# Mixture-of-experts block: expert units of fixed place, and shared units for the rows beyond 1024

## The chip, the cores and the metric

The kernel runs on one core of one Trainium2 chip. The metric is the device time of one execution in microseconds (us). The engines are named as in the profile: PE (TensorE, matrix multiplies), PEld (its weight loads), DVE (VectorE), ACT (ScalarE), POOL (GpSimd) and SP (SyncE, which here only issues DMAs). SBUF is the on-chip memory of 128 partitions, PSUM the banks that PE writes.

## The reference

Input x is 2 x 2048 tokens of 128 floats; the 4096 tokens are the rows of everything below. With the modulation `sa, ca, ga, sb, cb, gb` from a small matrix product:

```python
h = _layernorm(x) * (1 + ca) + sa
x = x + ga * causal_mean(h)              # uniform causal attention: a running mean over the tokens
h = _layernorm(x) * (1 + cb) + sb        # 4096 x 128
scores = softmax(h @ gate_weight.T).T    # 8 experts x 4096 tokens
vals, idx = top_k(scores.reshape(-1), 8192)        # the 8192 best (expert, token) pairs of all
gate = zeros(8, 4096); gate[idx // 4096, idx % 4096] = vals
y_e = gelu(h @ W1[e] + b1[e]) @ W2[e] + b2[e]      # 128 -> 512 -> 128, tanh gelu
out = sum_e gate[e] * y_e + gelu(h @ Ws1 + bs1) @ Ws2 + bs2
x = x + gb * out
```

The top-k is global, so the number of rows differs from expert to expert. With the inputs that the reference draws, the eight experts get 951, 1006, 992, 1018, 1166, 965, 1160 and 934 rows (computed from the reference on the host).

## The kernel before

Everything is float32; indices and rank sums go through float16. Tokens are handled in NB = 8 blocks of BLK = 512, each of NT = 4 tiles of 128.

- **Front.** Per block: layer norm (DVE statistics, POOL reciprocal roots, ACT scaling), transposes on PE, a running mean as a scan on DVE, second layer norm, logits. The normalised rows go to a DRAM table `rows_scratch` (row of 137 floats: 128 of h, 8 scores, 1 batch flag). SP stores the h part block by block (L304) and the scores of all rows in one DMA, `OWN` (L307).
- **Search.** 30 half steps find the 8192nd best score bit by bit (DVE counts, PE sums over partitions), while PE, ACT and SP run the shared FFN of the eight blocks (`up`, `gelu`, `down`, L1125 to L1169). One step of the loop over `NSTEP` is one 128-column chunk of the hidden layer. The finished shared blocks (`SHO`) are stored to `out` at the steps of `CLOSE_AT` (L310 to L314).
- **Lists.** `ties(K_CUM)` (L710) and `ties(K_DQ)` (L734) rank the chosen rows of each expert and lay all experts' lists one behind the other, each rounded up to whole units of 512 rows. So the expert of a unit is known only on the chip: `EIDI`, and the number of units `USED`, at most NU = 23. For each unit `idx_mask`, `idx_mm` and `idx_count` (L756, L1225, L769) turn ranks into 512 row numbers in `IDXB`; slots without a row point at 512 spare rows.
- **Units.** Unit v: POOL gathers its rows with four indirect DMAs (`gather`, L967), PE transposes them (`xt`), runs the two layers with ACT between (`gelu`, `ye`), transposes back (`yt`), DVE scales with gate and gb (`yo`, L821) and POOL adds the 512 rows into `out` with four accumulating indirect DMAs (`scatter`, L985). SP loads the unit's two weight matrices at the register address of its expert (`load_unit`, L259), DVE copies the expert's biases the same way (`biases`, L808).
- **Order on POOL.** First the gathers of AHEAD = 9 units, then for each unit its scatter followed by the gathers that `gathered(v)` allots to it (two for a while, later four). `scatter(v)` waits for `v_yo` (DVE finished the unit) and for the landing of the scatter before it; the first one waits for the stores of the shared blocks. Units from 16 on stand in `If(used > v)` on every engine. `yo(v)` waits until scatter v-2 has landed, since YO has two buffers. From unit ALONE - 1 = 12 on, a unit's chunks are no longer interleaved with those of the next.
- The expert weights `WU` (four slots) share their memory with the input blocks `X`.

## Time and profile before

| | us |
|---|---|
| median of 3 runs | 354.19 |
| lowest, highest run | 353.0, 357.59 |
| the profiled execution, its own time | 357.44 |
| its span (first to last instruction) | 355.4 |
| outside the span | 2.04 |

| engine | busy, us | share of the span |
|---|---|---|
| PE | 280.0 | 79% |
| POOL | 219.0 | 62% |
| DVE | 171.3 | 48% |
| PEld | 143.9 | 40% |
| ACT | 142.4 | 40% |

A share of busy time is a mean over stages that have different limits; the order of the work is read from the chain that ended last and from the timeline of each engine. In a timeline row the numbers are start and duration in us, then engine, line, operation, written tile, read tiles, shapes and count, and in brackets how long the engine stood idle before it and what ended that. "issue" is time in which the profile shows nothing that was waited for, "remote" an event whose sender it does not know.

### The profile page before, as it was taken

What the parts mean: (1) busy time and instruction counts of PE and PEld (TensorE: products, weight loads), DVE (VectorE), ACT (ScalarE), POOL (GpSimd) and SP (SyncE); (2) the same over time, 40 slices, a digit from 0 to 9 for tenths busy, and PEclk for the clock granted to TensorE, in tenths of its full rate; (3) what the DMA queues carried; (4) which work ended last, traced back from release to release, by engine and by line L of the source; (5) the groups of instructions that cost most, each with busy time, mean ns of one, the idle gap of its engine ahead of it and who ended that gap; (6) DMA issues with size and microseconds to landing.
All of it is one profiled execution on the core that took longest, in us unless ns stands there. A gap on an engine that the chain in (4) does not pass through costs nothing.

```text
span 355.4 us, 4695 instructions
## 1 busy us (share of the span) xinstructions
PE 280.0 (79%) x1039; PEld 143.9 (40%) x1039; DVE 171.3 (48%) x838; ACT 142.4 (40%) x237; POOL 219.0 (62%) x247
## 2 busy tenths in 40 slices
PE   5879768999986967699999999899929297598300
PEld 1657755343443534344544444344313043243100
DVE  2998764667685364556666654453323113202100
ACT  4658966354332223344454544354303033234100
POOL 4666851000045744757887887888878878778661
PEclk9989995899999889999999999999976969969755
DMA  7911220056032735424555545655555455233321
GB/s 194 313 33 32 59 62 0 30 70 8 0 83 70 202 94 128 108 72 89 102 102 97 97 56 89 96 99 102 101 98 92 58 92 103 47 40 38 33 25 14
DMA packets 44495, 28.68 MB, mean 81 GB/s; under 512 B 7784, under 2 KB 40367, under 8 KB 44464
## 3 DMA queue, kind: packets, MB, share of 16 engines
q0 software_dynamic: 12672, 9.78, 21.9%
q1 hardware_dynamic: 31666, 18.52, 20.3%
q8 instruction: 11, 0.18, 0.2%
q14 instruction: 20, 0.16, 0.2%
q10 hardware_dynamic: 126, 0.04, 0.0%
HBM read 18.72 MB, written 9.60 MB: 80 GB/s over the span
## 4 chain that ended last, share of the span: by engine, by line
POOL 35%; PE 21%; issue 18%; DVE 9%; DMA 5%; another core or an unknown queue 4%; ACT 2%; POOLq 1%; SPq 0%; DVEq 0%
POOL out_dram L993 28%; PE U L1135 6%; POOL R L981 6%; PE Y L1168 5%; DMA out_dram<-YO,IDXB 3%; DVE GJ L791 3%; PE Y L1066 2%; DMA XW<-in_L_attn_x_dram 2%; DVE HM L765 1%; PE R1b L1024 1%; PE R L1024 1%; PE LG L1087 1%; DVE ST L512 1%; DMA out_dram<-SHO 1%
## 5 line engine op out<-in xcount | busy, mean ns | idle before, releaser
L993 POOL DMA_INDIRECT out_dram<-YO,IDXB x72 | 113.9, 1582 | 27.3 <-issue 20.7
L981 POOL DMA_INDIRECT R<-rows_scratch,IDXB x72 | 70.1, 973 | 76.7 <-DVE IDXB L806 55.8
L1141 PE MATMUL U<-XT,XW 128*128 128x512 f32 x144 | 79.8, 650 | 6.2 <-issue 3.7
L441 ACT ACTIVATE HF<-U,CB 128x512 f32<-128x512 f32 x72 | 49.5, 687 | 57.4 <-PE U L1141 45.5
L1168 PE MATMUL Y<-HF,XW 128*128 128x512 f32 x144 | 72.4, 598 | 0.0
L844 DVE SCALAR_TENSOR_TENSOR YO<-R1b,GT,GBR 128x128 f32<-128x128 f32 x72 | 20.3, 344 | 93.6 <-DMA out_dram<-YO,IDXB 43.2
L1141 PEld LDWEIGHTS U<-XT,XW 128*128 128x128 f32 x144 | 27.6, 205 | 37.2 <-issue 29.9
L441 ACT ACTIVATE HF<-U,COL 128x512 f32<-128x512 f32 x32 | 21.8, 687 | 47.4 <-PE U L1135 28.9
L1135 PE MATMUL U<-H2F,WS 128*128 128x512 f32 x64 | 38.4, 684 | 0.0
L1168 PE MATMUL Y<-HF,WS 128*128 128x512 f32 x64 | 36.0, 646 | 0.0
L1168 PEld LDWEIGHTS Y<-HF,XW 128*128 128x128 f32 x144 | 26.0, 193 | 24.5 <-issue 24.3
L457 ACT ACTIVATE XT<-R 128x512 f32<-128x512 f32 x18 | 10.7, 597 | 40.7 <-PE R L1024 33.9
L832 DVE SCALAR_TENSOR_TENSOR GBR<-DIF,R,GBC 128x128 f32<-128x128 f32 x72 | 20.5, 345 | 3.5 <-DMA R<-rows_scratch,IDXB 2.0
L1024 PE MATMUL R<-CST,R 128*128 128x128 f32 x76 | 12.7, 293 | 11.7 <-DMA R<-rows_scratch,IDXB 10.6
L466 ACT ACTIVATE YE<-Y,CB 128x512 f32<-128x512 f32 x18 | 12.4, 687 | 20.2 <-PE Y L1168 18.8
L1024 PE MATMUL R1b<-CST,YE 128*128 128x128 f32 x72 | 12.2, 294 | 9.8 <-DVE YO L844 5.9
L791 DVE TENSOR_SCALAR_CACHE_REDUCE GJ<-R,UC 128x128 f32<-128x128 f32 x54 | 18.8, 348 | 1.3
L1237 PE MATMUL R<-DQ,HM 128*128 128x129 f16 x108 | 9.5, 225 | 11.9 <-DVE HM L765 11.8
L1024 PEld LDWEIGHTS R<-CST,R 128*128 128x128 f32 x76 | 9.6, 149 | 19.3 <-DMA R<-rows_scratch,IDXB 11.7
L1024 PEld LDWEIGHTS R1b<-CST,YE 128*128 128x128 f32 x72 | 7.8, 144 | 23.7 <-ACT YE L466 15.4
L1237 PEld LDWEIGHTS R<-DQ,HM 128*128 128x128 f16 x108 | 7.2, 98 | 24.0 <-DVE HM L765 20.2
L1168 PEld LDWEIGHTS Y<-HF,WS 128*128 128x128 f32 x64 | 11.6, 204 | 10.0 <-issue 10.0
(182 smaller groups left out, 353.7 us busy)
## 6 DMA issues: line engine op xcount, KB each, us to landing
XW<-in_L_ffn_W_dram SPq DMA_DIRECT2D x36, 256.0 KB
XW<-in_L_attn_x_dram SPq DMA_DIRECT2D x8, 256.0 KB, 6.2
rows_scratch<-HT SPq DMA_DIRECT2D x8, 256.0 KB, 3.3
out_dram<-SHO SPq DMA_DIRECT2D x8, 256.0 KB
R<-rows_scratch,IDXB POOLq DMA_INDIRECT x72
out_dram<-YO,IDXB POOLq DMA_INDIRECT x72
INV<-in_inv_dram SPq DMA_DIRECT2D x3, 256.0 KB, 5.1
WS<-in_L_ffn_Ws_dram SPq DMA_DIRECT2D x2, 256.0 KB, 5.2
```

The lines of the kernel that those rows point to most:

```text
L441: eng.activation(HF[:, g % RING, :], UB[g % 2][:, :], ACT.Gelu_apprx_tanh, bias=bias).then_inc(M["a_gelu"], 1)
L466: eng.activation(YE[:, v % 2, :], YB[u % 2][:, :], ACT.Identity, bias=CB2[:, v % 3, :]).then_inc(M["a_ye"], 1)
L791: n = step("v_ix", eng.tensor_scalar(GJ[:, :], at, SIG[:, i:i + 1], None, ALU.is_le, ALU.add, accum_out=c0[:, s:s + 1]))
L832: eng.scalar_tensor_tensor(GBR[:, t, :], DIF[:, :], XG[:, r, t, D + E:ROW], GBC[:, 0, :], ALU.mult, ALU.add)
L844: m = eng.scalar_tensor_tensor(YO[:, k, t, :], RB[1][:, t * P:(t + 1) * P], GT4[:, k, t:t + 1], GBR[:, t, :], ALU.mult, ALU.mult)
L981: eng.indirect_dma_start(XG[:, v % XR, s, :], None, rows_dram, bass.IndirectOffsetOnAxis(ap=IDXB[:, v, s:s + 1], axis=0)).then_inc(M[f"ld_ ...
L993: eng.indirect_dma_start(out, bass.IndirectOffsetOnAxis(ap=IDXB[:, v, s:s + 1], axis=0), YO[:, v % 2, s, :], None, compute_op=ALU.add).the ...
L1024: m = eng.transpose(bank[:, t * P:(t + 1) * P], src(t), IDENT)
L1135: eng.matmul(bank[:, :], WS[:, c * P:(c + 1) * P], H2F[:, u * BLK:(u + 1) * BLK], start=True, stop=True).then_inc(M["pe_up"], 1)
L1141: eng.matmul(bank[:, :], WU[:, v % WR, c * P:(c + 1) * P], XT[:, v % 2, :], start=True, stop=True).then_inc(M["pe_up"], 1)
L1168: eng.matmul(bank[:, :], down_weights(g), HF[:, g % RING, :], start=c == 0, stop=c == NC - 1).then_inc(M["pe_dn"], 1)
L1237: m = eng.matmul(o, HM[:, v % 2, ch, s * P:(s + 1) * P], DQ[:, ch, :], start=ch == 0, stop=ch == 1)
```

## The change

- Each expert has two units of its own, v = 2e and 2e + 1, with the first 1024 rows of its list (NS = 16 units). Rows beyond 1024 go in halves of 256 rows, each half of one expert, two halves to a unit ("pair"). The first pair, unit 16, is always run; more pairs stand in nested branches. NMAIN = 17 is the number of units that always run.
- The expert of units 0 to 15 is then a constant: the biases are read in place (`B1`, `B2`), the gate is read from the gathered row, and `EIDI`, `OH` and `USED` are made only for the halves, in a new function `overflow()` on DVE during unit 2, with a second set of ranks (`GTO`, `EQO`, `DQO`, `STO`) turned on PE and ACT during unit 3.
- Weights are packed on the host to 4 KB per partition and expert and loaded with one DMA. Experts 0 to 3 are loaded once `X` is free, in SP's queue ahead of the `OWN` store; expert 4 onward when a slot comes free.
- x, the table and `out` are laid out by partition: token j * 128 + p is row p * 32 + j. A block's part of x or `out` is then 2 KB in one piece per partition, at a distance of 16 KB from partition to partition.
- The scatters of one expert's two units touch different rows, so only those of even units wait for the landing of the two before. The pair waits for both and once more between its halves.
- In unit 16, `up`, `gelu`, `down` and `ye` are run in two halves of 256 columns.

The core of the diff:

```diff
-NU = 2 * NB + E - 1
+CAP = 2 * BLK
+NS = E * CAP // BLK
+HALF = BLK // 2
+NH = (TOPK - 2 * CAP) // HALF
+NU = NS + NH // 2
+NMAIN = NS + 1
 AHEAD = 9
-UMIN = TOPK // BLK
...
-ALONE = UMIN - 3
+ALONE = NMAIN - 4
...
-LOAD_AT = {(H0 + K_IDX) // 2 + 1 + 3 * i: i for i in range(WR)}
-    return min(max(NT * AHEAD + PER_GAP * (v + 1), NT * (v + 4)), NT * NU)
+    return min(max(NT * AHEAD + PER_GAP * (v + 1), NT * (v + 4)), NT * NMAIN)
...
-                eng.dma_start(X[:, b, :, :], src).then_inc(M[f"ld_x{b}"], 16)
+                eng.dma_start(X[:, b, :, :], by_partition(x)[:, b * NT:(b + 1) * NT, :]).then_inc(M[f"ld_x{b}"], 16)
...
+            def load_expert(e):
+                k = e % WR
+                if e < WR:
+                    eng.wait_ge(M["v_x2"], NB)
+                else:
+                    eng.wait_ge(M["pe_up"], NC * (NB + 2 * (e - WR) + 2))
+                    eng.wait_ge(M["pe_dn"], NC * (NB + 2 * (e - WR) + 2))
+                eng.dma_start(WU[:, k, :], wx[e, :, :]).then_inc(M[f"ld_wu{k}"], 16)
+
+            def load_pair(v):
+                eng.wait_ge(M["v_eid"], 4)
+                for h in range(2):
+                    n = 2 * (v - NS) + h
+                    k = slot(v, h)
+                    last = 2 * (E + n - WR) + 1 if n < WR else NS + (n - WR) // 2
+                    eng.wait_ge(M["pe_up"], NC * (NB + last + 1))
+                    eng.wait_ge(M["pe_dn"], NC * (NB + last + 1))
+                    r = eng.value_load(EIDI[0:1, n:n + 1], min_val=0, max_val=E - 1)
+                    eng.dma_start(WU[:, k, :],
+                                  wx[bass.ds(r, 1), :, :].rearrange("a p f -> p (a f)")).then_inc(M[f"ld_wu{k}"], 16)
...
+            for e in range(WR):
+                load_expert(e)
             eng.wait_ge(M["g_own"], 3)
-            eng.dma_start(rows_dram[0:S, D:ROW].rearrange("(t p) e -> p t e", p=P), OWN[:, :, :]).then_inc(M["st_sc"], 16)
+            eng.dma_start(by_partition(rows_dram)[:, :, D:ROW], OWN[:, :, :]).then_inc(M["st_sc"], 16)
...
-                    eng.dma_start(out[b * BLK:(b + 1) * BLK, :].rearrange("(t p) c -> p t c", p=P),
+                    eng.dma_start(by_partition(out)[:, b * NT:(b + 1) * NT, :],
+                if c == 2 and v >= 2 and v % 2 == 0 and v // 2 + WR - 1 < E:
+                    load_expert(v // 2 + WR - 1)
+                if c == 2 and v == NS - 4:
+                    load_pair(NS)
+            eng.wait_ge(M["v_used"], 1)
+            used = eng.value_load(USED[0:1, 0:1], min_val=NMAIN, max_val=NU)
+            pair(NMAIN)
...
-                if u >= NB:
-                    eng.wait_ge(M["v_cb1"], u - NB + 1)
-                eng.activation(HF[:, g % RING, :], UB[g % 2][:, :], ACT.Gelu_apprx_tanh,
-                               bias=bias).then_inc(M["a_gelu"], 1)
+                if v < NS:
+                    at = (E if u < NB else v // 2) * NC + c
+                    eng.activation(HF[:, g % RING, :], UB[g % 2][:, :], ACT.Gelu_apprx_tanh,
+                                   bias=B1[:, at:at + 1]).then_inc(M["a_gelu"], 1)
+                    return
...
+                for h in range(2):
+                    m = eng.activation(HF[:, g % RING, h * HALF:(h + 1) * HALF], UB[g % 2][:, h * HALF:(h + 1) * HALF],
+                                       ACT.Gelu_apprx_tanh, bias=CB1[:, v % 2, h, c:c + 1])
+                m.then_inc(M["a_gelu"], 1)
...
-                    eng.activation(DQ[:, :, 0:P], RB[2][:, 0:256].rearrange("p (k q) -> p k q", k=2),
-                                   ACT.Copy).then_inc(M["a_dq"], 1)
+                    eng.wait_ge(M["ld_uc"], 32)
+                    for ch in range(2):
+                        m = eng.activation(DQ[:, ch, 0:P], RB[2][:, ch * P:(ch + 1) * P], ACT.Identity,
+                                           bias=JUMP[:, ch:ch + 1])
+                    m.then_inc(M["a_dq"], 1)
+                    eng.wait_ge(M["pe_ov"], 1)
+                    eng.activation(DQO[:, :, 0:P], RB[2][:, 0:256].rearrange("p (k q) -> p k q", k=2),
+                                   ACT.Copy).then_inc(M["a_dqo"], 1)
...
+                    n = step("v_ds", eng.tensor_tensor_scan(CX[:, 1:256], TOT[:, 0:255], RM[:, 1:256], 0.0, ALU.add,
+                                                            ALU.mult))
...
+                    eng.tensor_scalar(GT, CX, float(CAP), None, ALU.min).then_inc(M["v_dq"], 1)
+                    eng.scalar_tensor_tensor(EQ, CX, float(CAP), CUM, ALU.min, ALU.add).then_inc(M["v_dq"], 1)
+
+                    eng.scalar_tensor_tensor(EQO, CX, -float(CAP), CUM, ALU.add, ALU.add).then_inc(M["v_ov"], 1)
+                    eng.scalar_tensor_tensor(OVER, by_expert(CX)[:, :, NB * NT - 1], -float(CAP),
+                                             by_expert(TOT)[:, :, NB * NT - 1], ALU.add,
+                                             ALU.add).then_inc(M["v_ov"], 1)
...
-                                                                      k=2)[:, :, 0]).then_inc(M["v_stc"], 1)
+                    eng.wait_ge(M["ld_uc"], 32)
+                    eng.tensor_tensor(STC[:, :], LG[:, 0:256].rearrange("p (k q) -> p k q", k=2)[:, :, 0], START,
+                                      ALU.add).then_inc(M["v_stc"], 1)
...
+            def overflow():
+
+                eng.wait_ge(M["v_ov"], 2)
+                n = step("v_ov", eng.tensor_scalar(UTI[:, 0, :], OVER, 0.0, float(HALF - 1), ALU.max, ALU.add))
+                eng.wait_ge(M["v_ov"], n)
+                n = step("v_ov", eng.tensor_scalar(UTI[:, 1, :], UTI[:, 0, :], 8, None, ALU.logical_shift_right))
...
+                eng.wait_ge(M["v_ov"], n)
+                off = BASE.unsqueeze(2).to_broadcast([P, E, NB * NT])
+                n = step("v_ov", eng.scalar_tensor_tensor(by_expert(EQO), by_expert(EQO), 0.0, off, ALU.max, ALU.add))
+                n = step("v_ov", eng.tensor_tensor(by_expert(GTO), by_expert(GTO), off, ALU.add))
...
+                    eng.wait_ge(M["a_ye"], v - 1)
+                for h in range(2):
+                    n = 2 * (v - NS) + h
...
+                    gate = XG[:, r, t, D + v // 2:D + v // 2 + 1] if v < NS else GT4[:, k, t:t + 1]
+                    m = eng.scalar_tensor_tensor(YO[:, k, t, :], RB[1][:, t * P:(t + 1) * P], gate,
+                                                 GBR[:, t, :], ALU.mult, ALU.mult)
+                m.then_inc(M["v_yo"], 1)
...
+            def landed(v, tiles=NT):
+                eng.wait_ge(M[f"st_sc{v % 2}"], 64 * (v // 2) + 16 * tiles)
 
             def scatter(v):
                 eng.wait_ge(M["v_yo"], v + 1)
-                if v:
-                    eng.wait_ge(M[f"st_sc{(v - 1) % 2}"], 64 * ((v - 1) // 2 + 1))
-                else:
+                if v == 0:
                     eng.wait_ge(M["st_out0"], 16 * (NB // 2))
                     eng.wait_ge(M["st_out1"], 16 * (NB // 2))
+                elif v >= NS or v % 2 == 0:
+                    landed(v - 2)
+                    landed(v - 1)
                 for s in range(NT):
+                    if v >= NS and s == NT // 2:
+                        landed(v, s)
                     eng.indirect_dma_start(
                         out, bass.IndirectOffsetOnAxis(ap=IDXB[:, v, s:s + 1], axis=0), YO[:, v % 2, s, :], None,
                         compute_op=ALU.add).then_inc(M[f"st_sc{v % 2}"], 16)
 
+                    eng.drain()
+                    landed(v)
...
+            for v in range(NMAIN):
+                scatter(v)
+                for q in range(gathered(v - 1), gathered(v)):
+                    gather(q // NT, q % NT)
             eng.wait_ge(M["v_used"], 1)
-            used = eng.value_load(USED[0:1, 0:1], min_val=UMIN, max_val=NU)
-            unit(0)
+            used = eng.value_load(USED[0:1, 0:1], min_val=NMAIN, max_val=NU)
+            pair(NMAIN)
+            eng.drain()
+            landed(NMAIN - 2)
+            landed(NMAIN - 1)
...
+    given["L0_attn_x"] = _np.ascontiguousarray(
+        given["L0_attn_x"].reshape(NB * NT, P, D).transpose(1, 0, 2)).reshape(S, D)
+
+    def packed(first, second):
+        e = first.shape[0]
+        turned = second.reshape(e, NC, P, D).transpose(0, 2, 1, 3).reshape(e, P, NC * D)
+        return _np.ascontiguousarray(_np.concatenate([first, turned], axis=2))
```

## Rows read from the trace of the kernel before

**Rows 1.** The page, shares of the chain that ended last, by engine.
```profile
POOL 35%; PE 21%; issue 18%; DVE 9%; DMA 5%; another core or an unknown queue 4%; ACT 2%; POOLq 1%; SPq 0%; DVEq 0%
```

**Rows 2.** The page, groups: count, busy us, mean ns of one, idle before.
```profile
L993 POOL DMA_INDIRECT out_dram<-YO,IDXB x72 | 113.9, 1582 | 27.3 <-issue 20.7
L441 ACT ACTIVATE HF<-U,CB 128x512 f32<-128x512 f32 x72 | 49.5, 687 | 57.4 <-PE U L1141 45.5
L1168 PE MATMUL Y<-HF,XW 128*128 128x512 f32 x144 | 72.4, 598 | 0.0
```

**Rows 3.** Timeline of POOL, last gathers of the head and the first scatter.
```profile
154.99 0.95 POOL L981 DMA_INDIRECT R<-rows_scratch,IDXB  x1 [2.95 <-DVE IDXB L806]
...
158.74 0.95 POOL L981 DMA_INDIRECT R<-rows_scratch,IDXB  x1 [0.30 <-DMA out_dram<-SHO]
161.13 1.63 POOL L993 DMA_INDIRECT out_dram<-YO,IDXB  x1 [1.44 <-DVE YO L844]
...
168.67 1.02 POOL L981 DMA_INDIRECT R<-rows_scratch,IDXB  x1 [0.30 <-issue]
```

**Rows 4.** Timeline of POOL, first scatters of units 12, 14 to 17, and the last.
```profile
283.04 1.62 POOL L993 DMA_INDIRECT out_dram<-YO,IDXB  x1 [0.30 <-issue]
...
308.34 1.62 POOL L993 DMA_INDIRECT out_dram<-YO,IDXB  x1 [0.31 <-issue]
...
321.01 1.62 POOL L993 DMA_INDIRECT out_dram<-YO,IDXB  x1 [0.30 <-issue]
...
330.93 1.55 POOL L993 DMA_INDIRECT out_dram<-YO,IDXB  x1 [2.43 <-DMA out_dram<-YO,IDXB]
...
340.50 1.55 POOL L993 DMA_INDIRECT out_dram<-YO,IDXB  x1 [2.45 <-DMA out_dram<-YO,IDXB]
...
346.08 1.55 POOL L993 DMA_INDIRECT out_dram<-YO,IDXB  x1 [0.30 <-issue]
```

**Rows 5.** The chain that ended last, between units 15 and 16: start, us, what.
```profile
326.94 3.21 DMA out_dram<-YO,IDXB
...
330.20 0.73 issue
```

**Rows 6.** Timeline of DVE, the scaling of units 0, 2 and 16.
```profile
159.72 1.13 DVE L844 SCALAR_TENSOR_TENSOR YO<-R1b,GT,GBR 128x128 f32<-128x128 f32 x4 [1.99 <-PE R1b L1024]
...
176.51 1.13 DVE L844 SCALAR_TENSOR_TENSOR YO<-R1b,GT,GBR 128x128 f32<-128x128 f32 x4 [2.14 <-PE R1b L1024]
...
322.71 1.13 DVE L844 SCALAR_TENSOR_TENSOR YO<-R1b,GT,GBR 128x128 f32<-128x128 f32 x4 [11.53 <-issue]
```

**Rows 7.** Timeline of all engines: biases on DVE, and the gelu of unit 0.
```profile
143.23 0.17 DVE L816 COPY CB<-COL 128x4 f32 x1 [1.01 <-issue]
...
143.52 0.69 ACT L441 ACTIVATE HF<-U,CB 128x512 f32<-128x512 f32 x1 [2.75 <-DVE CB L816]
```

**Rows 8.** Waits between 95 and 165 us: total us, times, longest us.
```profile
DVE CNB L781 <- remote: 15.8, 4, 4.5
```

**Rows 9.** Timeline of DVE, the third of these four waits.
```profile
139.36 0.16 DVE L781 TENSOR_TENSOR CNB<-PADM,R 128x3 f32<-128x3 f32 x1 [4.47 <-remote]
```

**Rows 10.** Timeline, all engines: end of the ranking.
```profile
97.44 0.38 PE L1210 MATMUL LG<-CST,TK 128*128 128x128 f32 x2
...
98.76 0.39 ACT L485 ACTIVATE DQ<-R 128x256 f16<-128x256 f32 x1 [1.28 <-PE R L1218]
```

**Rows 11.** Timelines of SP and POOL: the OWN store and the first gather.
```profile
76.13 0.51 SPq L307 DMA_DIRECT2D rows_scratch<-OWN  x1
...
101.66 1.23 POOL L981 DMA_INDIRECT R<-rows_scratch,IDXB  x1 [42.08 <-DVE IDXB L806]
```

**Rows 12.** The page: GB/s in 40 slices; a DMA's KB and median us to landing.
```profile
GB/s 194 313 33 32 59 62 0 30 70 8 0 83 70 202 94 128 108 72 89 102 102 97 97 56 89 96 99 102 101 98 92 58 92 103 47 40 38 33 25 14
...
rows_scratch<-OWN SPq DMA_DIRECT2D x1, 144.0 KB, 11.9
```

**Rows 13.** The chain that ended last, its first transfer: start, us, what.
```profile
2.65 6.04 DMA XW<-in_L_attn_x_dram
```

More of the change, by code:

```diff
@@ L277, in sync, with pair @@
+            def pair(v):
+                with eng.If(used > v):
+                    load_pair(v)
+                    if v + 1 < NU:
+                        pair(v + 1)
             eng.dma_start(IROW, inv[0:1, 0:BLK]).then_inc(M["ld_irow"], 16)
@@ L474, in scalar @@
                 if g is not None:
-                    with when(eng, g // NC - NB, used):
-                        gelu(g)
+                    gelu(g)
                 if s in ROWS_AT:
@@ L848, in half_step, with pair @@
+            def pair(v):
+                with eng.If(used > v):
+                    idx_mask(v)
+                    idx_count(v)
+                    biases(v)
+                    yo(v)
+                    if v + 1 < NU:
+                        pair(v + 1)
             def half_step(h):
@@ L868, in vector @@
                     if c == 0:
-                        if v + 1 < NU:
-                            biases(v + 1)
-                        if v >= 1 and v + AHEAD - 1 < NU:
+                        if v >= 1 and v + AHEAD - 1 < NMAIN:
                             idx_mask(v + AHEAD - 1)
+                    elif c == 1:
+                        if v == EXTRA:
+                            overflow()
+                        elif v == EXTRA + 1:
+                            starts()
+                        elif v == NS - 2:
+                            biases(NS)
                     elif c == NC + LAG - 1:
@@ L877, in vector @@
                             yo(v - 1)
-                        if v >= 1 and v + AHEAD - 1 < NU:
+                        if v >= 1 and v + AHEAD - 1 < NMAIN:
                             idx_count(v + AHEAD - 1)
+            eng.wait_ge(M["v_used"], 1)
+            used = eng.value_load(USED[0:1, 0:1], min_val=NMAIN, max_val=NU)
+            pair(NMAIN)
         def gpsimd(eng):
@@ new lines, in gather @@
+                if s == 0 or (v == 0 and s == NT // 2):
+                    eng.wait_ge(M["v_idx"], listed(v, s))
+                if s == 0:
+                    if v >= XR:
+                        eng.wait_ge(M["v_yo"], v - XR + 1)
+                        eng.wait_ge(M["pe_xt"], v - XR + 1)
+                    else:
+                        eng.wait_ge(M["st_sc"], 16)
+                        for k in range(NHT):
+                            eng.wait_ge(M[f"st_ht{k}"], 16 * len(range(k, NB, NHT)))
+                        eng.wait_ge(M["st_z"], 80)
@@ new lines, in xt @@
+            def xt(v):
+                eng.wait_ge(M[f"ld_xg{v % XR}"], 64 * (v // XR + 1))
+                if v:
+                    eng.wait_ge(M["a_xh"], v)
+                else:
+                    eng.wait_ge(M["v_ov"], 2)
+                transposes(RB[0], lambda t: XG[:, v % XR, t, 0:D]).then_inc(M["pe_xt"], 1)
+            def yt(v):
+                eng.wait_ge(M["a_ye"], v + 1)
+                if v:
+                    eng.wait_ge(M["v_yo"], v)
+                else:
+                    eng.wait_ge(M["v_out"], NB)
+                transposes(RB[1], lambda t: YE[:, v % 2, t * P:(t + 1) * P]).then_inc(M["pe_yt"], 1)
@@ L1259, in half_step, with pair @@
+            def pair(v):
+                with eng.If(used > v):
+                    idx_mm(v)
+                    xt(v)
+                    for c in range(NC):
+                        up(GS0 + NC * v + c)
+                    for c in range(NC):
+                        down(GS0 + NC * v + c)
+                    yt(v)
+                    if v + 1 < NU:
+                        pair(v + 1)
             def half_step(h):
@@ L1284, in tensor @@
                 if v >= 0:
-                    if c == 1 and v >= 1 and v + AHEAD - 1 < NU:
+                    if c == 0 and v == EXTRA + 1:
+                        overflow()
+                    if c == 1 and v >= 1 and v + AHEAD - 1 < NMAIN:
                         idx_mm(v + AHEAD - 1)
@@ L1290, in tensor @@
                     if g is not None and g >= GS0:
-                        with when(eng, g // NC - NB, used):
-                            down(g)
+                        down(g)
                     if c == 2 and v + 1 < ALONE:
```

551 lines of the change are left out of this document (279 added, 272 removed).

## Prediction

> **What bounds the kernel now.** I read the chain that ended last first: POOL holds 35% of it, more than any other engine [rows 1], although its busy share is below PE's. The page's groups say with what: 72 accumulating scatters of 1.58 us, four to a unit, so 18 units ran [rows 2]. That agrees with the row counts of the reference: 951, 1006, 992, 1018, 1166, 965, 1160 and 934 rows need 2+2+2+2+3+2+3+2 = 18 units of 512. POOL's timeline then splits the time after the search in two. From the first scatter, T0 = 161.13 [rows 3], the scatters follow one another almost without idle time: unit 12 begins at 283.04 [rows 4], (283.04 - 161.13) / 12 = 10.16 us a unit. PE, DVE and ACT are not the limit there: while they run free, DVE scales unit 0 at 159.72 and unit 2 at 176.51, one every 8.4 us [rows 6]. So after T0 only POOL's instructions and its waits count. Before T0 it is otherwise: POOL waits for row lists (2.95 us before the gathers of unit 8), and the first scatter waits 1.44 us for DVE's first scaled unit [rows 3], which comes from the interleaved work of PE, ACT and DVE. In that stretch DVE stands still four times for 15.8 us in all until an event whose sender the profile does not know [rows 8], 4.47 us the third time [rows 9].
>
> **After T0: the sum.** Six of the eight experts stay at two units; the overflows are 1166 - 1024 = 142 and 1160 - 1024 = 136 rows, one half of 256 each, so one pair: 17 units, and no branch is taken. I keep POOL's durations.
> - Units 0 to 13 keep their four scatters and their gathers (36 ahead, 2 a unit through unit 11, 4 in units 12 and 13; 68 in all). Their length stays 308.34 - 161.13 = 147.21 us [rows 4].
> - In its slot unit 14 also gathered the rows of unit 17, which is gone. Its slot shrinks from 321.01 - 308.34 = 12.67 to the bare four scatters, 168.67 - 161.13 = 7.54 [rows 3, 4]: -5.13.
> - The units at the end, before: 15 took 330.93 - 321.01 = 9.92, 16 took 340.50 - 330.93 = 9.57, and 17 to the end of the span 355.4 - 340.50 = 14.90, together 34.39. After: unit 16 still waits until unit 15 has landed, but stands in no branch; between landing (326.94 + 3.21 = 330.15) and scatter passed 0.78 us, 0.73 of it "issue" [rows 5], against a usual gap of 0.30 [rows 3], so 9.92 - 0.48 = 9.44. Then unit 16 to the end, 14.90, plus the new wait between its halves: 2.45 [rows 4] in place of a gap of 0.30, +2.15. Together 26.49: -7.90.
> - The landing waits taken from odd units give nothing in the middle: no scatter of units 12 or 14 was late [rows 4], its gap is the usual 0.30.
> - Unit 16 in halves is slower to compute. The scaling of unit 16 began at 322.71 [rows 6], 14.37 after the scatters of unit 14 (308.34). A 256-wide ACT instruction takes 0.39 [rows 10] against 0.687 for 512 [rows 2], so each pair of halves costs about 0.1 more, five pairs 0.5; the second half of `down` is all run after the last gelu, four chunks of half the columns at two products each, 8 x 0.598 / 2 = 2.4 by the mean [rows 2], where one whole chunk took 1.2: +1.2. So the unit is scaled 14.37 + 1.13 + 1.7 = 17.2 after unit 14 begins and can be scattered at 17.5, while POOL is there at 7.54 + 9.44 = 16.98: +0.5. Between 0 and 2.
> - The end: one more nested branch and drain fell in the 14.90. I take 0; it may give up to 1.5.
> Sum after T0: -5.13 - 7.90 + 0.5 = -12.5.
>
> **Before T0.** What is moved and what hides it:
> - Biases. DVE's register load and copies are gone: 1.01 us of "issue" ahead of the copy, and ACT's gelu of unit 0 waited 2.75 us for it [rows 7]. After it PE, ACT, the last lists and DVE's scaling all follow in order, so most of this shows in T0. The end of the last gathers allows it: their lists come out of the same chain, and POOL had 2.95 us of idle time there. I take -2.5; between 0 and -3.5.
> - Ranking. Some DVE steps go, but PE begins its transposes at 97.44 with no idle time before [rows 10], so nothing is gained; ACT writes `DQ` in two pieces rather than one of 0.39 us. 0, between -0.5 and +0.5.
> - The new `overflow()` puts some fifteen DVE instructions into unit 2, between 0.16 us for a narrow one [rows 9] and 0.4 for 256 columns (ACT's 0.39, [rows 10]), an estimated 4 us, and six PE instructions, two to 0.38 us [rows 10], into unit 3. DVE scales unit 2 at 176.51 + 1.13 = 177.64 [rows 6], while POOL comes to it at 161.13 + 2 x 10.16 = 181.45: 3.8 us of cover, growing by 1.7 a unit, beside the bias copies that are gone. 0; if the cover failed, 1 us once.
> - Weights. They are now in place early; before, no gelu or product waited for one on the chain. But in SP's queue four loads of 512 KB stand ahead of the `OWN` store, which was issued at 76.13 [rows 11] and took 11.9 us [rows 12]. Four issues cost about 2 us, 2 MB at 313 GB/s [rows 12] 6.7: `OWN` lands at about 76.1 + 2 + 6.7 + 11.9 = 96.7. The first gather waits for it and began at 101.66 [rows 11]. 5 us of cover: 0, at most +3.
> - x in pieces of 2 KB: the first block that the chain waits for took 6.04 us [rows 13] while the slice moved 313 GB/s [rows 12], so the bytes ahead of it count more than the piece. 0, between -1 and +2.
> Sum before T0: -2.5. Altogether -15.0.
>
> **The rivals.**
> 1. The four unknown stalls [rows 8, 9] go. Their cause is not in the profile. For it: the stretch in which they fall also carries the stores of the shared blocks, which now have a quarter of the pieces, and weight loads, which now come earlier. Against: the gathers, and the order of PE, ACT and DVE, stay. If all go, POOL's 36 gathers become the limit: (158.74 - 154.99) / 3 = 1.25 us apiece [rows 3], 45.0 from 101.66 [rows 11], T0 about 147.2, 13.9 earlier instead of 2.5. Altogether -26.4: 328.
> 2. Transfers to and from `out` and x slow down, since partitions now lie 16 KB apart. The landing of a scatter, 3.21 us [rows 5], stands on the path three times at the end (before unit 16, between its halves, after it), and from about 4.5 us on also before each of the six even units 2 to 12, since the last scatter of unit 0 starts at 168.67 - 1.86 = 166.81 [rows 3] and the next unit at 161.13 + 10.16 = 171.29. With a landing L: 3 (L - 3.21) + 6 (L - 4.5). At L = 4.2 this is 3 us and 342; from L = 5.8 on it exceeds 15.0 and the kernel is slower than before; at 6.5 it is 22, about 361. For it speaks only the distance; against it that a scatter's 128 rows of 512 bytes were already scattered over a tile, and that its time is mostly issue (1.55 of 3.21).
> The Trainium skill (DMA: Bandwidth & Descriptors, Latency and other measured facts) reports that copies whose partitions lie a large power of two apart lose rate, the more the larger the distance, and that padding restores it. No row here has such a distance yet; 16 KB is far below the distances that it lists, so by it the mild case, L about 4.2 and 342, is nearer than the slower one.
> 3. The first gather waits for `OWN`. Each us of its landing past 101.7 moves POOL's head; the idle time that POOL has anyway absorbs some 3 us (2.95 before the gathers of unit 8, [rows 3]). With 10 us of delay beyond that point: 339 + 7 = 346.
> 4. The change does not do what it says: a second pair, if there were three halves. Gather, compute and scatter would follow one another, about 25 us, giving 364. The counts leave 114 and 120 rows of room in the halves.
>
> **How the numbers follow.** The profiled execution took 357.44, its span plus 2.04; the sum makes it 357.4 - 15.0 = 342.4. The median of the runs, 354.19, lies 3.25 lower; the same sum gives 339.2. The forecast, stalls kept, 339 (335 to 343): 0.52. Rival 1, wholly or in part, 326 to 334: 0.27. Rival 2 in its mild form or rival 3, 342 to 351: 0.14, of which 0.04 above 347. Rival 2 in its strong form: 0.05, of which 0.04 above 361. Rival 4: 0.02. Range 327 to 346. About 2% is what runs of this kernel can tell from no change, their spread being 353.0 to 357.59; 2% is 347.1 and 361.3. Faster 0.52 + 0.27 + 0.10 = 0.89, same 0.04 + 0.01 = 0.05, slower 0.04 + 0.02 = 0.06.
>
> **What would show it.** 68 scatters and 68 gathers on POOL; slot 14 of 7.5 us; a wait of about 2.4 us before unit 16 and one inside it; T0 near 158.6; no ACT wait for bias copies in unit 0; `OWN` landed before the first gather; DVE's "remote" waits still there (rival 1: gone, gathers back to back from 101 to 147). The prediction is wrong if a scatter's landing is not near 3.2, if POOL's pace of 10.16 changes, or if T0 moves otherwise than by 1 to 4 us.

## The result, and the profile after

The changed kernel takes 345.51 us (median; 339.92 to 347.13) against 354.84 (353.0 to 357.59) before. The ratio of the two is 0.9645, interval 0.9589 to 0.9701; it is formed from the runs within 1.5% of each kernel's fastest, so it lies below the 0.974 of the medians. The forecast was 339.0, range 327 to 346. The profiled execution took 347.83, its span 345.8: 9.6 less than the one before, where the sum said 15.0.

The page of the changed kernel: the shares of the chain that ended last, and the two groups of POOL (busy us, mean ns | idle before).

```profile
POOL 46%; issue 21%; PE 19%; DVE 4%; DMA 3%; ACT 2%; POOLq 1%; SPq 0%; DVEq 0%
...
L1092 POOL DMA_INDIRECT out_dram<-YO,IDXB x68 | 107.5, 1582 | 30.7 <-issue 23.4
L1074 POOL DMA_INDIRECT R<-rows_scratch,IDXB x68 | 66.3, 974 | 74.5 <-DVE IDXB L879 55.0
```

68 scatters at the duration of [rows 2], so 17 units, and POOL's share of the chain is up from 35% [rows 1] to 46%. POOL's timeline: the first gather of each run ahead of the first scatter, that scatter, then the first scatters of units 14, 15 and 16, the second half of unit 16 and the last one.

```profile
101.38 1.23 POOL L1074 DMA_INDIRECT R<-rows_scratch,IDXB  x1 [42.30 <-DVE IDXB L879]
...
121.08 0.95 POOL L1074 DMA_INDIRECT R<-rows_scratch,IDXB  x1 [4.54 <-DVE IDXB L879]
...
134.82 0.94 POOL L1074 DMA_INDIRECT R<-rows_scratch,IDXB  x1 [4.04 <-DVE IDXB L879]
...
148.64 0.94 POOL L1074 DMA_INDIRECT R<-rows_scratch,IDXB  x1 [4.13 <-DVE IDXB L879]
...
163.42 1.63 POOL L1092 DMA_INDIRECT out_dram<-YO,IDXB  x1 [5.07 <-DVE YO L923]
...
311.36 1.62 POOL L1092 DMA_INDIRECT out_dram<-YO,IDXB  x1 [0.31 <-issue]
...
319.00 1.55 POOL L1092 DMA_INDIRECT out_dram<-YO,IDXB  x1 [0.30 <-issue]
...
329.36 1.55 POOL L1092 DMA_INDIRECT out_dram<-YO,IDXB  x1 [3.23 <-issue]
...
334.68 1.55 POOL L1092 DMA_INDIRECT out_dram<-YO,IDXB  x1 [1.91 <-DMA out_dram<-YO,IDXB]
336.54 1.55 POOL L1092 DMA_INDIRECT out_dram<-YO,IDXB  x1 [0.30 <-issue]
```

Against [rows 3, 4] the time splits at the first scatter, T0:

| stretch | before | foretold | after |
|---|---|---|---|
| start to T0 | 161.13 | 158.6 | 163.42 |
| units 0 to 13 | 147.21 | 147.2 | 147.94 |
| slot of unit 14 | 12.67 | 7.54 | 7.64 |
| unit 15 to unit 16 | 9.92 | 9.44 + 0.5 | 10.36 |
| from unit 16 to the end (before: units 16 and 17) | 24.47 | 17.05 | 16.44 |
| T0 to the end | 194.27 | 181.7 | 182.38 |

The stretch behind T0 came to -11.9 for -12.5. The miss is ahead of it: T0 moved by +2.3 in place of -2.5, and the scatter waited 5.07 us for DVE's first scaled unit, where it had waited 1.44 [rows 3]. Waits of DVE and ACT between 95 and 165 us (in total, times, longest):

```profile
DVE CNB L853 <- remote: 13.3, 3, 4.5
...
ACT HF L464 <- remote: 9.9, 3, 4.1
...
DVE SHO L731 <- remote: 2.1, 1, 2.1
```

The unknown stalls of [rows 8] are still there, 15.4 us of DVE for 15.8. One of them, all engines, in the run of eight gathers that began at 121.08:

```profile
128.28 0.51 PE L1375 MATMUL R<-DQ,HM 128*128 128x129 f16 x6
...
128.63 0.28 PE L1375 MATMUL LG<-DQ,HM 128*128 128x129 f16 x2
...
128.74 1.07 PE L1236 MATMUL U<-H2F,WS 128*128 128x512 f32 x2
...
129.84 0.94 POOL L1074 DMA_INDIRECT R<-rows_scratch,IDXB  x1 [0.30 <-issue]
...
132.34 0.16 DVE L853 TENSOR_TENSOR CNB<-PADM,R 128x3 f32<-128x3 f32 x1 [4.37 <-remote]
132.38 0.69 ACT L464 ACTIVATE HF<-U,COL 128x512 f32<-128x512 f32 x1 [4.08 <-remote]
```

By the profile's model of its ends PE is through with a list's product at 128.91 and with a chunk of `up` at 129.81, yet DVE, which waits for the one, and ACT, which waits for the other, both go on at 132.3, some 1.5 us after the eighth gather ended (130.78). The semaphore events that the same trace keeps show that it is the signals that are late, and not the products: for five groups of products in a row, which end by the profile between 128.91 and 131.97, PE's signals are all recorded between 132.32 and 132.51, in the order of the products. Three of the five groups are products of 512 columns, two to a group, at some 1.02 us a group; they cannot all have been made in those 0.2 us. Before, the same four runs ended at 111.67, 123.87, 137.71 and 152.04 and DVE went on at 111.70, 125.53, 139.36 [rows 9] and 152.51. The gathers of two lists stand back to back, hold up the next two lists, and so the next eight gathers stand back to back too: a cycle of 13.8 us (121.08, 134.82, 148.64; before 114.17, 128.00, 141.83). After the change the cycle lies half a period (6.9 us) later; which part of the change moved it is not shown. One resumption does not fit so simply: the first run has twelve gathers after the change (101.38 to 116.54), and DVE's wait of 2.1 us ended within it, at 112.87.

### The profile page after: what moved, and what is told of

Same layout as the page of the kernel before. It is cut to its first block, busy times and chain, and to the rows that moved or that the text cites. A ratio compares the mean times of both kernels' runs of the same rounds, so it can differ in the third digit from the quotient of the medians.

```text
span 345.8 us, 4085 instructions
## 1 busy us (share of the span) xinstructions
PE 271.7 (79%) x1033; PEld 144.8 (42%) x1033; DVE 158.6 (46%) x758; ACT 139.1 (40%) x238; POOL 209.2 (61%) x242
## 4 chain that ended last, share of the span: by engine, by line
POOL 46%; issue 21%; PE 19%; DVE 4%; DMA 3%; ACT 2%; POOLq 1%; SPq 0%; DVEq 0%
POOL out_dram L1092 28%; POOL R L1074 17%; PE U L1236 6%; PE Y L1278 5%; DMA out_dram<-YO,IDXB 2%; PE Y L1167 2%; PE R L1125 1%; PE LG L1188 1%; DVE ST L560 1%; PE U L1125 1%; ACT H2F L400 1%; DMA XW<-in_L_attn_x_dram 1%; PE R1b L1125 1%; PE Y L1134 1%; POOLq L1115 1%
## 5 line engine op out<-in xcount | busy, mean ns | idle before, releaser
L1092 POOL DMA_INDIRECT out_dram<-YO,IDXB x68 | 107.5, 1582 | 30.7 <-issue 23.4
L1074 POOL DMA_INDIRECT R<-rows_scratch,IDXB x68 | 66.3, 974 | 74.5 <-DVE IDXB L879 55.0
L464 ACT ACTIVATE HF<-U,COL 128x512 f32<-128x512 f32 x96 | 65.9, 687 | 100.8 <-PE U L1243 45.1
L1243 PE MATMUL U<-XT,XW 128*128 128x512 f32 x128 | 68.7, 628 | 2.9 <-issue 2.9
L1282 PE MATMUL Y<-HF,XW 128*128 128x512 f32 x128 | 65.5, 604 | 0.0
L923 DVE SCALAR_TENSOR_TENSOR YO<-R1b,R,GBR 128x128 f32<-128x128 f32 x64 | 18.0, 344 | 92.2 <-DMA out_dram<-YO,IDXB 53.5
L1243 PEld LDWEIGHTS U<-XT,XW 128*128 128x128 f32 x128 | 24.3, 202 | 28.7 <-issue 25.2
L1282 PEld LDWEIGHTS Y<-HF,XW 128*128 128x128 f32 x128 | 22.8, 193 | 19.6 <-issue 19.6
L493 ACT ACTIVATE YE<-Y,COL 128x512 f32<-128x512 f32 x16 | 11.0, 687 | 13.1 <-PE Y L1282 13.1
L703 DVE TENSOR_SCALAR_CACHE_REDUCE TK<-SCT,TI 128x256 f32<-128x256 f32 x30 | 14.4, 479 | 1.1
```

Of the source, the lines that this page charges most:

```text
L464: eng.activation(HF[:, g % RING, :], UB[g % 2][:, :], ACT.Gelu_apprx_tanh, bias=B1[:, at:at + 1]).then_inc(M["a_gelu"], 1)
L923: m = eng.scalar_tensor_tensor(YO[:, k, t, :], RB[1][:, t * P:(t + 1) * P], gate, GBR[:, t, :], ALU.mult, ALU.mult)
L1074: eng.indirect_dma_start(XG[:, v % XR, s, :], None, rows_dram, bass.IndirectOffsetOnAxis(ap=IDXB[:, v, s:s + 1], axis=0)).then_inc(M[f"ld_ ...
L1092: eng.indirect_dma_start(out, bass.IndirectOffsetOnAxis(ap=IDXB[:, v, s:s + 1], axis=0), YO[:, v % 2, s, :], None, compute_op=ALU.add).the ...
L1243: eng.matmul(bank[:, :], weights(v, 0, c, 0), XT[:, v % 2, :], start=True, stop=True).then_inc(M["pe_up"], 1)
L1282: eng.matmul(bank[:, :], weights(v, 0, c, 1), HF[:, g % RING, :], start=c == 0, stop=c == NC - 1).then_inc(M["pe_dn"], 1)
```

## The experiments

Theory A: long runs of gathers on POOL hold up what PE signals to DVE and ACT, and this swallowed the saving ahead of T0. Rival B: the stores of the shared blocks, or a rhythm of PE's own program. F is the start of the first gather. It lay between 97.3 and 101.9 from run to run, even where all edits come behind it (only experiment 2 puts it off on purpose), so distances from F are compared. F goes with the clock that PE was granted over the first 97 us: 97.3 at a mean of 0.98 (5, 7, 8), 99.7 to 100.0 at 0.95 (1, 3, 10), and 101.3 to 101.9 at 0.93 (both first profiles, 4, 9, 11). The exception is 6, with 99.4 at 0.98. The clock was not varied by itself.

**1. Pauses.** Ahead of the gathers of units 1 to 8:

```diff
+if s == 0 and 0 < v < AHEAD:
+    eng.wait_ge(M[f"ld_xg{v - 1}"], 64)
```

> The changed kernel, but before the gathers of each of units 1 to 8 POOL waits until the rows of the unit before have landed, so that no more than four gathers follow one another ahead of the first scatter. Theory A (long runs of gathers on POOL hold up what PE signals to DVE and ACT; the saving of 2.5 us ahead of the first scatter was swallowed by these stalls): no wait of DVE for an unknown sender over 1 us between 95 and 165 (now 13.3 us in three and 2.1 us in one), lists every 4.75 us as between the first two (101.27, 106.01), but POOL itself then needs 36 x 1.25 us of gathers and eight pauses of some 2 us from 101.4, so the first scatter is no earlier than about 162 and the time stays at 343 to 348. Theory B (the stores of the shared blocks, or PE's program by its own rhythm of 13.8 us, cause the stalls): the waits stay, 13 to 16 us, and with the pauses on top the first scatter comes at 165 to 175, the time 347 to 357.

Measured: 346.87 us. POOL's first gather, the first one after a pause and the first scatter:

```profile
99.72 1.23 POOL L1076 DMA_INDIRECT R<-rows_scratch,IDXB  x1 [41.93 <-DVE IDXB L879]
...
107.10 0.94 POOL L1076 DMA_INDIRECT R<-rows_scratch,IDXB  x1 [2.35 <-issue]
...
162.73 1.63 POOL L1094 DMA_INDIRECT out_dram<-YO,IDXB  x1 [0.30 <-issue]
```

All that DVE waited for between 95 and 165 us:

```profile
DVE CNB L853 <- PE LG L1377: 10.0, 8, 2.4
DVE YO L923 <- PE R1b L1127: 4.0, 2, 3.7
DVE STO L825 <- PE R L1358: 1.1, 1, 1.1
DVE STC L777 <- PE LG L1334: 1.0, 1, 1.0
DVE CNB L853 <- issue: 0.7, 1, 0.7
DVE SHO L731 <- PE R1b L1127: 0.3, 1, 0.3
```

No unknown sender is left. DVE began to scale unit 0 at 143.06, 43.3 us after F; in the changed kernel it was 60.6. That the time stays is the pauses: POOL reaches the scatter at 162.73 by itself (0.30 of idle time before it). As A says. The instruction queues moved six packets between 98 and 160 us here and six in the changed kernel, so the number of instruction fetches does not make the stalls; experiment 2 speaks against late fetches too.

**2. All lists ahead of the gathers.**

```diff
+if v == 0 and s == 0:
+    eng.wait_ge(M["v_idx"], listed(6, 0))
```

> The changed kernel, but POOL starts its first gather only when the list of unit 6 is made, so seven lists are made with no gather beside them and 28 gathers then stand in one run. Theory A (runs of gathers cause the stalls): no wait for an unknown sender among lists 0 to 6, which come 4.75 us apart, the seventh at about 101.3 + 6 x 4.75 = 130 (now 148.6 for the gathers of unit 7); then stalls inside the long run of gathers, and the first scatter at 130 + 36 x 1.25 = 175 or later, the time 357 or more. Theory B (stores of the shared blocks, or PE's own rhythm): the waits of some 4 us stand every 13.8 us with no gather beside them, the seventh list comes at about 142, the first scatter at 187 or later, the time 369 or more.

Measured: 365.92 us. The lists of units 1 and 6 on DVE, and DVE's resumptions in the run of gathers:

```profile
103.00 0.16 DVE L879 TENSOR_TENSOR IDXB<-CNB 128x4 uint32<-128x4 f32 x1
...
125.00 0.16 DVE L879 TENSOR_TENSOR IDXB<-CNB 128x4 uint32<-128x4 f32 x1
...
149.37 0.69 DVE L731 TENSOR_TENSOR SHO<-R1b,X 128x512 f32<-128x512 f32 x1 [7.90 <-remote]
...
170.37 0.16 DVE L853 TENSOR_TENSOR CNB<-PADM,R 128x3 f32<-128x3 f32 x1 [19.79 <-remote]
```

With no gather beside them the lists come every 4.4 us and nothing stalls: against B, by which the cycle goes on. Then 32 gathers run from 126.07 to 166.1, and DVE stands for 7.9 and 19.8 us. (It stands for 12.9 us ahead of these two; there PE itself waited 7.6 us for the rows of unit 0.) The instruction queues moved no packet between 148 and 173 us, so no late fetch ended the stall of 19.8 us. Six signals of PE whose products end by the profile between 151.7 and 156.3 are all recorded between 170.34 and 171.27. PE starves with DVE and ACT; its first product after the run:

```profile
171.85 2.05 PE L1245 MATMUL U<-XT,XW 128*128 128x512 f32 x2 [15.52 <-issue]
```

The first scatter came at 181.90.

**3. Stores of six shared blocks left out.**

```diff
-eng.dma_start(by_partition(out)[:, b * NT:(b + 1) * NT, :], ...)
+if b >= NB - 2:
+    eng.dma_start(by_partition(out)[:, b * NT:(b + 1) * NT, :], ...)
...
-if b >= 2:
-    eng.wait_ge(M[f"st_out{b % 2}"], 16 * (b // 2))    # DVE, ahead of SHO
```

> The changed kernel without six of the eight stores of the shared expert's blocks (only the last two are stored; the output lacks the others). Theory A (runs of gathers): the waits for an unknown sender stay at 13 to 16 us, the first scatter at 160 to 165, the time 340 to 348. Theory B1 (these stores cause the stalls): the waits vanish until the last two stores, the first scatter comes at about 163.4 - 13 = 150, the time is about 332.

Measured: 345.79 us, first scatter at 161.46. Waits between 95 and 165:

```profile
ACT HF L465 <- remote: 16.3, 5, 5.7
DVE SHO L730 <- remote: 6.3, 2, 3.5
DVE CNB L852 <- remote: 2.7, 1, 2.7
```

DVE lost less (9.0, below the 13 to 16 expected), ACT more (16.3 for 9.9); the stalls stay, and T0 - F is 61.4 (62.0 with the stores). These stores are not the cause.

**4 and 11. Shorter pauses.** One clear of 128x512 ahead of each of units 1 to 8, or two:

```diff
+if s == 0 and 0 < v < AHEAD:
+    eng.memset(SPARE[:, v, :], 0.0)        # 4; in 11 two of them
```

> The changed kernel, but POOL clears a spare tile of 128x512 (0.52 us where POOL clears ZERO at the start) before the gathers of each of units 1 to 8, so that a run of gathers is broken by a pause of about 0.8 us without a wait for any transfer. Theory A in the form that it is the unbroken issue of gathers on POOL: the waits for an unknown sender vanish, the first scatter comes at 101.4 + 36 x 1.25 + 8 x 0.8 = 153, the time is about 335. Theory A in the form that it is the gathers' transfers under way, which so short a pause does not drain: waits of 10 us and more stay, the first scatter at 160 to 168, the time 342 to 350. Theory B (stores or PE's own rhythm): the same as the second form.

> The changed kernel with two clears of 128x512 (1.4 us) in place of one ahead of the gathers of each of units 1 to 8. Theory A2: as in the run with 28 gathers ahead one short wait at most (2.5 us there), between the 7.3 us or so with one clear and none with 2.05 us; the first scatter 36 x 1.25 + 8 x 1.4 = 56.2 us after the first gather, or up to 2.5 us later, the time 337 to 342. Rival (the number of instructions between gathers counts, not the length of the pause): waits as with one clear, the first scatter 57 us or more after the first gather.

Measured: 340.58 us with one clear (ratio to the kernel before 0.9542, 0.9493 to 0.9591), 338.24 with two (0.9531, 0.9449 to 0.9613). With one, DVE's waits for an unknown sender are halved (7.3 us, T0 56.7 after F), which is neither of the two forms of A that were expected:

```profile
DVE CNB L854 <- remote: 5.9, 2, 3.0
...
DVE SHO L732 <- remote: 1.4, 2, 0.7
```

With two there is none, and POOL runs from the first gather to the first scatter without one wait for a list:

```profile
101.94 1.23 POOL L1078 DMA_INDIRECT R<-rows_scratch,IDXB  x1 [42.29 <-DVE IDXB L880]
...
106.97 1.01 POOL L1068 MEMSET SPARE<- 128x512 f32 x2
...
112.96 1.01 POOL L1068 MEMSET SPARE<- 128x512 f32 x2
...
154.93 1.77 POOL L1096 DMA_INDIRECT out_dram<-YO,IDXB  x1 [0.30 <-issue]
```

A unit takes 5.99 us (112.96 - 106.97) in place of 5.0, so the pause costs 1.0, less than the 1.4 expected, and T0 is 53.0 after F.

**5. The kernel before, with the pauses of 1.** The same two lines there.

> The kernel before with the pause of the first experiment (POOL waits for the landing of the unit before, units 1 to 8). It measures the term that missed, with the stalls taken away. In the changed kernel with this pause DVE began to scale unit 0 at 143.06, 43.3 us after the first gather (99.72). Theory A with the prediction's term (the bias copies for each unit cost 2.5 us on the path to unit 0, hidden in the changed kernel by the shifted stalls): here no wait for an unknown sender either, and unit 0 is scaled 45.8 us after the first gather. Rival (the bias copies never cost anything, and the term was wrong in itself): 43.3 us. The first scatter is set by POOL's pauses in both, about 63 us after the first gather; time 353 to 359, no gain over the kernel before.

Measured: 359.2 us, no unknown sender; unit 0 is scaled at 144.06, 46.7 after F (97.37). So without stalls the kernel before needs 3.4 us more than the changed one (43.3). With them it needs 2.6 less (58.1 [rows 6, 11] against 60.6; against 58.7 and 58.3 in experiments 9 and 7, 0.6 and 0.2 less).

**12. The bias copies alone put back**, beside the pauses of 1: DVE reads the expert's number and copies, ACT waits.

```diff
+r = eng.value_load(EU[0:1, v:v + 1], min_val=0, max_val=E - 1)
+eng.tensor_copy(CBM1[:, v % 2, :], ...)    # row r of B1; the same for B2
...
+    eng.wait_ge(M["v_cm1"], v + 1)         # ACT, ahead of gelu
```

> The changed kernel with the pause of the first experiment, and with the bias copies of the kernel before put back for the sixteen fixed units (DVE reads the expert's number and copies both biases, ACT waits for them), and nothing else undone. Without stalls unit 0 was scaled 43.3 us after the first gather in the changed kernel and 46.7 in the kernel before. Theory (the copies are the term of 2.5 us, and stalls hid it): 45.8 us, at least 45. Rival 1 (the 3.4 us between the two come from elsewhere, as the slower lists of the kernel before): 43.3 to 44. From the first scatter on nothing changes, since POOL sets the pace: 181 to 183 us to the end.

Measured: 348.06 us; first gather and scaling of unit 0:

```profile
98.79 1.23 POOL L1101 DMA_INDIRECT R<-rows_scratch,IDXB  x1 [39.69 <-DVE IDXB L885]
```

```profile
143.45 1.13 DVE L942 SCALAR_TENSOR_TENSOR YO<-R1b,R,GBR 128x128 f32<-128x128 f32 x4 [3.40 <-PE R1b L1152]
```

44.7 after F: between the two. By these executions, one of each kernel, the copies cost 1.3 of the 3.4 us, less than the 2.5 of the sum; where the rest comes from stays open. From T0 to the end 183.3.

**6. A small clear before every gather.**

```diff
+if v < AHEAD:
+    eng.memset(SPARE[:, NT * v + s, :], 0.0)    # 128x64
```

> The changed kernel with a small clear (128x64) on POOL ahead of each of the 36 gathers before the first scatter, so that a gather comes every 1.66 us (0.95 + 0.30, and 0.11 + 0.30 for the clear) and never every 1.25 us, but with no long pause at all. Theory A1 (the rate of the gathers counts: at 1.25 us each PE's signals are held up, at 1.46 on the mean, as with one pause of 0.84 us to four gathers, half of it, at 1.76 none): no or next to no waits for an unknown sender (under 2 us in all), unit 0 scaled some 43 to 46 us after the first gather, the first scatter 36 x 1.66 = 60 us after the first gather, the time 342 to 346. Theory A2 (a pause long enough to let what is under way drain is needed, whatever the rate): waits of 10 us or more as in the changed kernel, the first scatter 62 us or more after the first gather, time 345 to 352.

Measured: 345.48 us, 15.2 us of DVE's waits for an unknown sender. But the edit did not do what was expected of it:

```profile
104.76 0.95 POOL L1077 DMA_INDIRECT R<-rows_scratch,IDXB  x1
105.71 0.17 POOL L1067 MEMSET SPARE<- 128x64 f32 x1
106.03 0.95 POOL L1077 DMA_INDIRECT R<-rows_scratch,IDXB  x1 [0.15 <-issue]
```

The clear fits into the gap of 0.30 that POOL leaves anyway, so a gather still comes every 1.27 us. Rate (A1) and length of run (A2) are not told apart by it.

**7. Eight more gathers behind T0**, into a spare tile:

```diff
+if AHEAD <= v < NMAIN and s == 0:
+    eng.indirect_dma_start(SPARE[:, v - AHEAD, :], None, rows_dram, ...)
```

> The changed kernel with the first gather of each of units 9 to 16 issued a second time, into a spare tile: eight more gathers on POOL, all after the first scatter. It doubles a term of the sum. If POOL's instructions and waits alone count after the first scatter, as the prediction has it: from the first scatter to the end 182.4 + 8 x 1.25 = 192.4 us. Rival (PE's chain or the landings of the scatters set the pace, with POOL only busy beside them): 182 to 186 us.

Measured: 350.45 us; span 348.5, first scatter

```profile
156.92 1.63 POOL L1097 DMA_INDIRECT out_dram<-YO,IDXB  x1 [4.64 <-DVE YO L924]
```

so 191.6 from T0 to the end, 9.2 more than 182.4 for ten expected. Behind T0 POOL's instructions set the time. Ahead of T0 this kernel is the changed one: 59.7 from F to T0.

**8. Fewer gathers ahead, earlier scatters.**

```diff
-PER_GAP = 2
+PER_GAP = 3
-    return min(max(NT * AHEAD + PER_GAP * (v + 1), NT * (v + 4)), NT * NMAIN)
+    return min(max(28 + PER_GAP * (v + 1), NT * (v + 4)), NT * NMAIN)
```

with two clears ahead of each of units 1 to 6.

> The changed kernel with two clears of 128x512 (some 1.4 us) on POOL ahead of the gathers of each of units 1 to 6, 28 gathers ahead of the first scatter in place of 36, and three in place of two after each scatter of a unit. Theory A1 (rate): at (4 x 1.25 + 1.4) / 4 = 1.6 us a gather no stall, unit 0 scaled 44.5 us after the first gather, so the first scatter at about 101.3 + 44.5 = 145.8 (POOL itself needs 28 x 1.25 + 6 x 1.4 = 43.4), and with eight gathers more behind it 182.4 + 10.0 = 192.4 to the end: span 338, time 340. Theory A2 (a long pause is needed): waits of 6 to 12 us stay, the first scatter at 152 to 158, the time 346 to 352.

Measured: 345.6 us (342.0 to 346.88) for 340 expected; ratio to the kernel before 0.9768, 0.9715 to 0.9821. From T0 to the end it took 192.6 as expected, but T0 came 50.1 after F for 44.5, with one wait for an unknown sender:

```profile
127.00 0.16 DVE L854 TENSOR_TENSOR CNB<-PADM,R 128x3 f32<-128x3 f32 x1 [2.47 <-remote]
```

POOL stood idle for 9.66 us until unit 0 was scaled: gathers taken from ahead of T0 only come back behind it.

**9. The changed kernel again,** in one series with 10 to 12.

> The changed kernel as it is, once more, beside the others on the same chip: how far its own time and the phase of its stalls move from run to run. Theory A: the first list comes anywhere between 97 and 102 (as in the runs so far), the stalls hold DVE for 13 to 17 us again, unit 0 is scaled 58 to 61 us after the first gather (60.6 in its first profile, 58.3 in the run with extra gathers, which is the same up to there), the median time is 342 to 347. Rival (the late first scatter of its first profile was an exception): 55 us or less.

Measured: 342.62, 345.85 and 346.61 us (a fourth value, 923.58, lies far out and is not used). DVE's stalls are 15.6 us, unit 0 is scaled 58.7 after F, T0 lies 60.1 after F, and 183.1 to the end. The late T0 was no exception.

**10. A pause after every six gathers.**

```diff
+q = NT * v + s
+if q and q % 6 == 0 and v < AHEAD:
+    eng.wait_ge(M[f"ld_xg{(q - 1) // NT}"], 16 * ((q - 1) % NT + 1))
```

> The changed kernel, but POOL waits for the landing of the gather before it after every six of the 36 gathers ahead of the first scatter: runs of 7.5 us, five pauses of 2.05 us (that is what the pause costs in the first experiment). Theory A2 (a run holds up PE's signals from some 7 us on, and a pause in which everything lands clears it): no wait for an unknown sender over 1.5 us, the first scatter 36 x 1.25 + 5 x 2.05 = 55 us after the first gather, the time 336 to 340. If six are already too many: waits of 4 to 8 us in all, the first scatter 57 us or more after the first gather, 340 to 344.

Measured: 339.96 us (0.9585, 0.9479 to 0.9691), one stall, T0 54.6 after F:

```profile
DVE CNB L853 <- remote: 3.0, 1, 3.0
```

Six in a row, at 1.6 us a gather over the pause, still stalled once. Four in a row at 1.5 did not in 11, but did once, for 2.5 us, in 8, which has the same two clears up to there. So length of run and rate are not told apart, with one execution of each.

| | F | DVE's unknown waits | F to scaling of unit 0 | F to T0 | T0 to end |
|---|---|---|---|---|---|
| before | 101.66 | 15.8 | 58.1 | 59.5 | 194.3 |
| changed, first profile | 101.38 | 15.4 | 60.6 | 62.0 | 182.4 |
| changed, again (9) | 101.36 | 15.6 | 58.7 | 60.1 | 183.1 |
| pause until landing, four gathers (1) | 99.72 | 0 | 43.3 | 63.0 | 181.5 |
| two clears, four gathers (11) | 101.94 | 0 | 46.2 | 53.0 | 181.7 |
| before, pause until landing (5) | 97.37 | 0 | 46.7 | 65.3 | 194.6 |

Between 97 and 160 us PE's granted clock was 0.92 in both profiles of the changed kernel, and 1.00 in 1, 5 and 11. So the gain in the scaling of unit 0 (60.6 to 43.3) may come in part from the higher clock, beside the 15.4 us of DVE's waits. The stretch behind T0 hardly moves: 181.5 to 183.3 in all profiles that keep the changed kernel's order there, against 194.3 and 194.6.

## Why the prediction held, and where it did not

The median, 345.51, lies in the range, 0.5 below its upper end, but not in the 335 to 343 of the forecast itself. It falls in the 342 to 351 that were given to rivals 2 and 3, whose mechanisms came to little over 1 us or did not come. So the range held by the size of the saving behind T0, and in part by luck: the step ahead of T0 failed. T0 was to lie near 158.6 and lies at 163.42.

- *After T0, -12.5*: -11.9. The slot of unit 14 came as worked out (7.64 for 7.54), and experiment 7 shows the premise, that POOL sets the pace. The total of the end came close, but partly because errors cancel. The 0.5 for the halves did not come: unit 16 was scaled from 324.69 on, long before POOL was there.

```profile
324.69 1.13 DVE L923 SCALAR_TENSOR_TENSOR YO<-R1b,GT,GBR 128x128 f32<-128x128 f32 x4 [10.51 <-PE R1b L1125]
```

  Nor did the 0.48 that the missing branch was to save: from the landing of unit 15 (324.57 + 3.72 = 328.29) to the scatter at 329.36 passed 1.07 us, more than the 0.78 before. The landing itself took 0.5 longer. In all, unit 16 started 0.4 later than the sum. The way from there to the end was 0.6 shorter than 17.05, since the wait between the halves was 1.91 and not 2.45.
- *Biases, -2.5 in T0*: this step failed. The wait of 2.75 [rows 7] is indeed gone; the gelu of unit 0 now waits for PE:

```profile
142.76 0.69 ACT L464 ACTIVATE HF<-U,COL 128x512 f32<-128x512 f32 x1 [1.23 <-PE U L1243]
```

  But T0 follows from the cycle of stalls, which the sum took for a fixed block of 15.8 us. It is not fixed: its phase is set by when lists and gathers meet. F to T0 was 59.5 before and 62.0, 60.1 and 59.7 (7) after, so +0.2 to +2.6 in place of -2.5. Where the stalls are gone the term was mis-sized as well: the copies alone are worth 1.3 (12), the whole change 3.4 (5 against 1).
- *Rival 1 (the stalls go by themselves)*: no. It named the stores and weight loads of that stretch; with no weight load left in it, and without six of the stores, the stalls stay. Its price was right in kind: in experiment 11 T0 is 53.0 after F, within 0.5 of the 45.5 (147.2 - 101.66) that it gave the gathers alone and eight pauses of 1.0. (36 gathers of 1.25 us make 45.0; the prediction does not say where its other 0.5 comes from.)
- *Rival 2 (16 KB between partitions)*: not as a slowdown of the kernel. The landing before unit 16 took 3.72 us by the chain, 3.21 before [rows 5]. In the other profiles it was anything from 3.21 (1) and 3.47 (11) to 4.21 (10) and 4.54 (9), so it is sometimes longer, by up to 1.3 us. In the first profile that adds up to little over 1 us: the wait between the halves was 1.9 us in 9, 10 and 11 too, and of the even units before it only unit 6 began late (at 225.18, after 0.95 us of idle time for the usual 0.30), which is most of the 0.7 us by which units 0 to 13 took longer than the sum. Whether the distance makes these landings longer is not shown.

```profile
324.57 3.72 DMA out_dram<-YO,IDXB
```

  The Trainium skill (DMA: Bandwidth & Descriptors, Latency and other measured facts) has copies at a pitch of 512 KiB still near their full rate. The trace is in keeping with that at 16 KB, without settling it: a block of x landed after 6.8 us in the median, for 6.2 before.
- *`OWN` behind the weights (rival 3)*: four loads took 2.06 us to issue, and `OWN`, issued at 77.89, landed 15.8 us later, at 93.7 for the 96.7 of the sum. That is ahead of F, which was not later (101.38 for 101.66).

```profile
75.79 2.06 SPq L281 DMA_DIRECT2D XW<-in_wx_dram  x4
77.89 0.67 SPq L331 DMA_DIRECT2D rows_scratch<-OWN  x1
```

- *Rival 4 (a second pair)*: no, 68 scatters.

What stays open: why a run of gathers holds up PE's signals to DVE and ACT, whether length or rate decides, and what in the change moved the cycle. That the dense gathers cause the stalls is shown, since pausing POOL alone removes them (1, 5, 11) or shrinks them (4, 8, 10); how they do it is not. In experiment 2 the last signals came only at 170.4, 4.3 us after the run's last gather ended, but others had passed at 149.4 and 155.7 in the middle of it.

## What to carry to other kernels

A wait for an unknown sender is not a fixed cost: look at what the engines that seem to have no part in it do at that moment, in each of its cases. Here eight gathers in a row on POOL cost the other engines about 4 us each time; two idle clears after every four gathers, 1.0 us each time, removed all of it in experiment 11 (and all but 2.5 us in 8) and gave the fastest version, 338.24 us, beside 342.6 to 346.6 for the changed kernel in the same series. A saving on a path that runs through such a cycle should be counted only after the cycle itself is explained.
